# Two attention stages with a shared key: other orders of the items on four engines

## Chip, cores, metric

One core of one Trainium2 chip runs the whole program. The metric is device time in microseconds (us) of one launch; lower is better. Before the change the median of 3 runs is 4288.39 us (4288.26 to 4291.33).

## The reference, cut to what matters

`x` is 32 batches of 256 rows of 256 numbers, `ctx` has the same shape. Two gated layers follow each other; the change touches the cross attention of each, in which all 16 heads share one key and one value of width 16 ("shared key").

```python
def layer0_attention(q, k, v):                    # stage A: q = layernorm(x), k = v = ctx
    qp = (q @ Wq + bq).reshape(b, s, 16, 16).transpose(0, 2, 1, 3)
    kp, vp = k @ Wk + bk, v @ Wv + bv             # one key, one value for all heads
    attn = softmax(einsum('bhqd,bkd->bhqk', qp, kp))
    return merge(einsum('bhqk,bkd->bhqd', attn, vp)) @ Wo + bo
def layer1_attention(q, kv):                      # stage C
    qp = q @ Wq.T
    idx = argmax(einsum('bld,bmd->blm', qp, kv))  # nearest context row of each query row
    mk, mv = split(take_along_axis(kv, idx) @ Wkv.T)
    attn = softmax(einsum('bhld,bmd->bhlm', heads(qp), mk) / 4)
    return merge(einsum('bhlm,bmd->bhld', attn, mv)) @ Wc.T
x = x + tanh(g_xattn[0]) * layer0_attention(layernorm(x), ctx, ctx)
x = x + tanh(g_ffn[0])   * bitlinear_ffn(layernorm(x))               # stage B
x = x + tanh(g_xattn[1]) * layer1_attention(layernorm(x), ctx)
x = x + tanh(g_ffn[1])   * block(layernorm(x))                       # own attention, then four experts
```

## The kernel before

The program runs its stages one behind the other: a load, `mqa("A")`, `bit_ffn`, `mqa("C")`, `mha`, `experts`. The change is in `mqa` alone, which both shared-key stages use. There one step is one batch, 32 steps in all; steps 2 to 27 are a loop of two steps per turn, the others are written out. Each engine runs a program of its own, and semaphores join them. Batches overlap: in step s the stage prepares batch s+2, computes plain scores of batch s+1 (only for the row maxima), transposed scores and exponentials of batch s, and finishes batch s-1.

An engine works strictly in the order of a string of items: `PAIR_PE` (TensorE), `PAIR_ACT` (ScalarE), `PAIR_DVE` (VectorE). A trailing "-" marks an item of the batch before. The items are:

- `x0` to `x7` on TensorE (`both`): two transposed-score tiles of batch s (line 855, then line 863, which adds the negated maxima) and two plain-score tiles of batch s+1 (line 840). ScalarE's `t0` to `t15` (line 591) take the exponentials, VectorE's `s0` to `s15` (line 693) the maxima. Each kind has three PSUM banks, so a tile waits until the tile three before it has been read.
- `NM0`, `NM1-`: GpSimd's `neg_max` splits the maxima in three bf16 parts once `s7` or `s15` is done, TensorE transposes them (line 918), ScalarE evicts them (line 620).
- `v0`, `v1-`: exponentials times values, for half of the heads (line 882), evicted by ScalarE (line 600); `T0`, `T1-`: transposed back (line 899), divided by VectorE (lines 702, 707); `OT-`: transpose of the result (line 775); `PR-`: output projection (line 911), then `post` on VectorE adds it to `x` (line 718) and takes the row statistics (line 721).
- `p0`, `p1`, ...: preparation of batch s+2. `p0` transposes the normalised rows (line 775), `p1` makes the queries (line 801). GpSimd's `split` cuts the queries in a high and a low part; SyncE stores them to DRAM (line 394) and reads them back stacked in 12 loads (line 407), 6 for each half of the heads; the first 6 must have landed before the plain scores of the next step's `x0`. In A `p2` makes key and value; in C `p2` makes the scores for the nearest row (line 811), VectorE's `nearest` finds it, `p3`, `p4`, `p5` gather key and value. `N` on VectorE normalises batch s+3. The words `NM0`, `NM1` in the VectorE strings name nothing that VectorE does.
- GpSimd's own order in a step is fixed in its `step`: `stationary`, `ones` (which waits for `v1-`), `split`, `neg_max` 0, `keys`, `bias` (A only), `neg_max` 1 (which waits for `s15`).

All items with letters v, T, O, P, p, N on TensorE share two PSUM work banks in turn (`number`, `place`): item k may start when item k-2 has been evicted. The bank of each is worked out from the TensorE string.

Of the kernel before, what the change touches and what calls it, by code (L numbers as in the profile page):

```python
# [27 lines left out]
def sl(i, n):  # L28
# [4 lines left out]
F32R = mybir.dt.float32r  # L33
PARTS = ((0, 0), (0, 1), (1, 0))
PAIR_PE = {
    "A": "x0 NM1- v1- x1 p0 T1- x2 p1 x3 OT- x4 p2 x5 NM0 v0 x6 PR- x7 T0",
    "C": "x0 p0 NM1- x1 p1 x2 p2 x3 v1- x4 p4 T1- p3 x5 p5 OT- x6 v0 NM0 PR- x7 T0",
}
PAIR_ACT = {
    "A": "t0 t1 NM1- v1- t2 t3 p0 t4 t5 p1 t6 t7 OT- t8 t9 p2 t10 t11 NM0 v0 t12 t13 t14 t15",  # L40
    "C": "t0 t1 p0 NM1- t2 t3 p1 t4 t5 t6 t7 v1- t8 t9 p4 p3 t10 t11 p5 OT- t12 t13 v0 NM0 t14 t15",
}
PAIR_DVE = {
    "A": "s0 s1 s2 s3 s4 s5 T1- s6 s7 NM0 s8 s9 N p2 s10 s11 s12 s13 PR- s14 s15 NM1 T0",
    "C": "s0 s1 s2 s3 s4 s5 p2 s6 s7 NM0 s8 s9 T1- s10 s11 p5 N s12 s13 PR- s14 s15 NM1 T0",
}


# [5 lines left out]
class Kernel:  # L54
# [154 lines left out]
    def mqa(self, kind):  # L209
# [4 lines left out]
        with ExitStack() as c:  # L214
# [132 lines left out]
            def freed(engine, s, x):  # L347
                k, w = place(s, x)
                engine.wait_ge(free[k], w + 1)

            def known(b, least):
                return not (isinstance(b, int) and b < least)

# [75 lines left out]
            def _(pool):  # L429
# [90 lines left out]
                def prologue():  # L520
# [7 lines left out]
                    neg_max(started(-1), 0)  # L528
                    neg_max(started(-1), 1)

                def step(s):
                    i = s[0]
                    if there(i, "s0"):
                        stationary(at(s, 1))
                        ones(at(s, 1))
                    if there(i, "p0"):
                        split(at(s, 2))
                    if there(i, "s0"):
                        neg_max(s, 0)
                    if there(i, "p0"):  # L540
                        keys(at(s, 2))
                        if not gathered:
                            bias(at(s, 2))
                    if there(i, "NM1"):
                        neg_max(s, 1)

                steps(pool.Fori, prologue, step, lambda s: None)

            @block.scalar
            def _(act):  # L550
                s_ = nc.scalar
                norm_on_scalar(act)
                s_.preload_act_table(ACT.Exp)
                act.wait_ge(w_in, 16 * NW)

                def prep(k, s):
                    x = f"p{k}"
                    b, _, n = at(s, 2)
                    f = filled(act, s, x)
                    w = w_bank[f]  # L560
                    w2 = w.rearrange("p (m s) -> p m s", m=2)
                    if k == 0:
                        s_.activation(XNT[:], w2, ACT.Copy).then_inc(free[f], 1)
                    elif k == 1:
                        if known(b, 2):
                            act.wait_ge(qs_ready, 2 * (b - 1))
                        if gathered:
                            s_.activation(QF[:, n], w2, ACT.Copy, scale=DK ** -0.5).then_inc(free[f], 1)
                        else:
                            s_.activation(QF[:, n, 0], w2[:, 0], ACT.Identity, bias=PB[:, 0:1])  # L570
                            s_.activation(QF[:, n, 1], w2[:, 1], ACT.Identity, bias=PB[:, 1:2]).then_inc(free[f], 1)  # L571
                    elif x == KV_ITEM:
                        if known(b, 2):
                            act.wait_ge(ka_ready, b - 1)
                        if gathered:
                            s_.activation(KF[:, n], w[:, 0:S], ACT.Copy).then_inc(kf_ready, 1)
                        else:
                            s_.activation(KF[:, n], w[:, 0:S], ACT.Identity, bias=PB[:, 2:3]).then_inc(kf_ready, 1)
                    elif k == 3:
                        s_.activation(OHT[:], w_bank_b[f][:, 0:2 * S].rearrange("p (m s) -> p m s", m=2), ACT.Copy).then_inc(free[f], 1)  # L580
                    else:
                        s_.activation(KVP[:], w[:, 0:2 * KVW].rearrange("p (m s) -> p m s", m=2), ACT.Copy).then_inc(free[f], 1)

                def exps(s, t):
                    b, _, n = s
                    act.wait_ge(st_ready, 16 * b + t + 1)
                    if t == 0 and known(b, 1):
                        filled(act, at(s, -1), "v0")
                    if t == 8 and known(b, 1):
                        filled(act, s, "v1-")  # L590
                    s_.activation(EX[:, exp_slot(t)], st_bank[bank(n, t)], ACT.Exp).then_inc(exp_done, 1)  # L591

                def raw_half(s, x):
                    i = s[0]
                    f = filled(act, s, x)
                    if x == "v0" and known(i, 1):
                        filled(act, at(s, -1), "T0")
                    if x == "v1-" and known(i, 2):
                        filled(act, at(s, -1), "T1-")
                    s_.activation(OV[:, int(x[1])], w_bank[f], ACT.Copy).then_inc(free[f], 1)  # L600

                def item(x, s):
                    if not there(s[0], x):
                        return
                    if x[0] == "p":
                        prep(int(x[1]), s)
                    elif x[0] == "t":
                        exps(s, int(x[1:]))
                    elif x[0] == "v":
                        raw_half(s, x)  # L610
                    elif x == "OT-":
                        f = filled(act, s, x)
                        s_.activation(OT[:], w_bank[f].rearrange("p (m s) -> p m s", m=2), ACT.Copy).then_inc(free[f], 1)
                    elif x in ("NM0", "NM1-"):
                        m = int(x[2])
                        b, _, n = at(s, 1 - m)
                        f = filled(act, s, x)
                        if known(b, 2):
                            act.wait_ge(st_ready, 16 * (b - 1))
                        s_.activation(NMT[:, n, m], w_bank_b[f][:, 0:512], ACT.Copy).then_inc(free[f], 1)  # L620

                def prologue():
                    for i in (-2, -1):
                        for k in range(NPREP):
                            if not gathered or k != 2:
                                prep(k, started(i))
                    item("NM0", started(-1))

                def step(s):
                    for x in PAIR_ACT[kind].split():  # L630
                        item(x, s)

                def tail(s):
                    item("v1-", s)
                    item("OT-", s)

                steps(act.Fori, prologue, step, tail)
# [124 lines left out]
            def _(pe):  # L762
# [122 lines left out]
                def item(x, s):  # L885
# [6 lines left out]
                    elif x[0] == "p":  # L892
                        prep(int(x[1]), s)
                    elif x in ("T0", "T1-"):
                        k = int(x[1])
                        freed(pe, s, "v0" if x == "T0" else "v1-")
                        f = use(s, x)
                        for u in range(4):
                            t_ = tr(w_bank[f][:, u * P:(u + 1) * P], OV[:, k, u * P:(u + 1) * P], self.IDF[:])
                        t_.then_inc(full[f], 1)  # L900
                    elif x == "OT-":
                        freed(pe, at(s, -1), "T0")
                        freed(pe, s, "T1-")
                        f = use(s, x)
                        transpose_rows(w_bank[f], O).then_inc(full[f], 1)
                    elif x == "PR-":
                        freed(pe, s, "OT-")
                        f = use(s, x)
                        for t in range(2):
                            for cc in range(DC):  # L910
                                t_ = mm(w_bank[f][:, t * D:(t + 1) * D], OT[:, cc, t * P:(t + 1) * P], Wo[:, cc], start=cc == 0, stop=cc == DC - 1)
                        t_.then_inc(full[f], 1)
                    elif x in ("NM0", "NM1-"):
                        m = int(x[2])
                        pe.wait_ge(nm_step, 8 * at(s, 1 - m)[0] + 4 * m + 4)
                        f = use(s, x)
                        for u in range(4):
                            t_ = tr(w_bank_b[f][:, u * P:(u + 1) * P], NMS[:, m, u, :], self.IDB[:])
                        t_.then_inc(full[f], 1)
# [1621 lines left out]
```

## Time and profile before

| | |
|---|---|
| median of 3 runs | 4288.39 us |
| profiled execution, its time | 4295.33 us |
| profiled execution, its span | 4293.5 us |
| TensorE busy | 3882.2 us, 90% |
| VectorE busy | 2342.1 us, 55% |
| ScalarE busy | 1992.5 us, 46% |
| GpSimd busy | 1007.8 us, 23% |
| mean granted TensorE clock | 0.940 |

The page gives busy time per engine over the span; the windows view gives for any stretch its bounds, its length, the busy us of TensorE (matmuls), its weight loads, VectorE, ScalarE and GpSimd with the count of instructions, then the granted TensorE clock as a share of full speed (1.00 is 2.4 GHz, 0.50 is 1.2 GHz), the DMA share and GB/s; the timeline gives merged instructions with their start, and in brackets how long the engine stood idle before them and who ended that. A busy TensorE is not one at full speed, so the clock column is to be read beside it.

### The profile page before, as it was taken

What the parts mean: (1) busy time and instruction counts of PE and PEld (TensorE: products, weight loads), DVE (VectorE), ACT (ScalarE), POOL (GpSimd) and SP (SyncE); (2) the same over time, 40 slices, a digit from 0 to 9 for tenths busy, and PEclk for the clock granted to TensorE, in tenths of its full rate; (3) what the DMA queues carried; (4) which work ended last, traced back from release to release, by engine and by line L of the source; (5) the groups of instructions that cost most, each with busy time, mean ns of one, the idle gap of its engine ahead of it and who ended that gap; (6) DMA issues with size and microseconds to landing.
All of it is one profiled execution on the core that took longest, in us unless ns stands there. A gap on an engine that the chain in (4) does not pass through costs nothing. (4 is left out here: it accounts for less than half of the span.)

```text
span 4293.5 us, 80917 instructions
## 1 busy us (share of the span) xinstructions
PE 3882.2 (90%) x25940; PEld 2738.1 (64%) x25962; DVE 2342.1 (55%) x5373; ACT 1992.5 (46%) x3548; POOL 1007.8 (23%) x2672
## 2 busy tenths in 40 slices
PE   5999999656669999999979999999899999999999
PEld 3555555344456655556546666666688888888888
DVE  5555555589956666666546666666533333333333
ACT  2555555488835555555535555555423223232232
POOL 2333333100012222222235555555200000000000
PEclk9999999888868999999879999999899999999999
DMA  4222222100011111111100000000201000000000
GB/s 138 69 67 65 69 64 72 39 1 0 0 39 54 58 56 58 55 59 59 42 10 21 20 20 20 20 20 25 91 15 30 15 29 15 15 29 15 29 15 15
DMA packets 150008, 164.20 MB, mean 38 GB/s; under 512 B 18192, under 2 KB 139024, under 8 KB 149904
## 3 DMA queue, kind: packets, MB, share of 16 engines
q1 hardware_dynamic: 149904, 162.85, 11.9%
q8 instruction: 61, 1.00, 0.1%
q14 instruction: 43, 0.35, 0.0%
HBM read 104.06 MB, written 58.72 MB: 38 GB/s over the span
## 5 line engine op out<-in xcount | busy, mean ns | idle before, releaser
L693 DVE TENSOR_REDUCE a_neg_max<-psum 128x2 f32<-128x512 f32 x512 | 329.3, 686 | 236.6 <-PE psum L840 234.1
L693 DVE TENSOR_REDUCE c_neg_max<-psum 128x2 f32<-128x512 f32 x512 | 327.8, 684 | 138.4 <-PE psum L840 135.9
L591 ACT ACTIVATE c_exps<-psum 128x512 f32<-128x512 f32 x512 | 278.0, 595 | 250.8 <-PE psum L863 250.7
L1376 DVE TENSOR_REDUCE d_neg_max<-psum 128x2 f32<-128x256 f32 (+1 forms) x512 | 261.2, 552 | 201.7 <-PE psum L1515 199.5
L591 ACT ACTIVATE a_exps<-psum 128x512 f32<-128x512 f32 x512 | 278.0, 595 | 140.9 <-PE psum L863 140.4
L1277 ACT ACTIVATE d_exps<-psum 128x512 f32<-128x512 f32 (+1 forms) x512 | 223.4, 488 | 227.2 <-PE psum L1542 225.6
L2467 PE MATMUL psum<-e_hidden_l,e_e_l_high 128*128 128x512 f32 x1024 | 320.9, 394 | 0.0
L2408 DVE SCALAR_TENSOR_TENSOR e_y<-psum,wts,e_y 128x192 f32<-128x192 f32 x256 | 107.0, 418 | 246.6 <-PE psum L2486 246.6
L2467 PEld LDWEIGHTS psum<-e_hidden_l,e_e_l_high 128*128 128x128 f32 x1024 | 192.9, 188 | 45.1
L450 POOL TENSOR_TENSOR c_pool_dump<-c_pool_hold 128x1 f32<-128x1 f32 x288 | 56.0, 194 | 648.6 <-PE psum L882 297.7
L1515 PE MATMUL psum<-d_k_by_parity,d_q_high_low 32*128 32x256 f32 (+1 forms) x1536 | 207.8, 374 | 0.0
L1539 PE MATMUL psum<-d_q_by_parity,d_k_stationary 32*128 32x512 f32 (+1 forms) x1536 | 205.2, 370 | 0.0
L2467 PE MATMUL psum<-e_hidden_l,e_e_l_low 128*128 128x512 f32 x512 | 202.0, 394 | 0.0
L2373 DVE CAST e_hidden_l<-e_hidden_f 128x512 fp32r<-128x512 f32 x160 | 70.9, 443 | 235.8 <-ACT e_hidden_f L2271 235.8
L2271 ACT ACTIVATE e_hidden_f<-psum 128x512 f32<-128x512 f32 x160 | 94.6, 599 | 223.4 <-PE psum L2467 223.2
L2486 PE MATMUL psum<-e_out_weights,e_hidden_e_up 128*128 128x192 f32 x1024 | 169.1, 326 | 0.0
L2486 PEld LDWEIGHTS psum<-e_out_weights,e_hidden_e_up 128*128 128x128 f32 x1024 | 166.1, 190 | 0.0
L450 POOL TENSOR_TENSOR a_pool_dump<-a_pool_hold 128x1 f32<-128x1 f32 x288 | 56.4, 196 | 459.1 <-ACT a_q L571 181.1
L2467 PE MATMUL psum<-e_xt,e_e_w_high 128*128 128x512 f32 x512 | 160.5, 394 | 0.0
L882 PE MATMUL psum<-a_exps,a_v_ones 128*32 128x512 f32 x1024 | 158.5, 748 | 0.6 <-issue 0.6
L855 PE MATMUL psum<-c_q_stacked,c_k_stationary 48*128 48x512 f32 x512 | 152.0, 538 | 3.1 <-ACT c_exps L591 1.8
L855 PE MATMUL psum<-a_q_stacked,a_k_stationary 48*128 48x512 f32 x512 | 149.0, 510 | 4.3 <-ACT a_exps L591 3.0
(385 smaller groups left out, 9358.5 us busy)
## 6 DMA issues: line engine op xcount, KB each, us to landing
a_q_stacked<-q_high_low SPq DMA_DIRECT2D x384, 64.0 KB, 2.3
c_q_stacked<-q_high_low SPq DMA_DIRECT2D x384, 64.0 KB, 2.3
q_high_low<-a_q_high_low SPq DMA_DIRECT2D x32, 512.0 KB, 2.7
q_high_low<-c_q_high_low SPq DMA_DIRECT2D x32, 512.0 KB, 2.7
x_all<-in_x_dram SPq DMA_DIRECT2D x4, 2048.0 KB, 16.0
a_ctx<-in_ctx_t_dram SPq DMA_DIRECT2D x32, 256.0 KB, 2.8
c_ctx<-in_ctx_t_dram SPq DMA_DIRECT2D x32, 256.0 KB, 2.8
x_rows<-d_x SPq DMA_DIRECT2D x32, 256.0 KB, 2.2
```

The lines of the kernel that those rows point to most:

```text
L450: g.tensor_tensor(POOL_DUMP[:, k:k + 1], POOL_HOLD[:], POOL_HOLD[:], ALU.add)
L591: s_.activation(EX[:, exp_slot(t)], st_bank[bank(n, t)], ACT.Exp).then_inc(exp_done, 1)
L693: v.tensor_reduce(NM[:, h % 2, :, 2 * e + h // 2, m], sc_bank[bank(n, u)].rearrange("p (t k) -> p t k", t=2), AX.X, ALU.max, negate=True). ...
L855: mm(st_bank[bank(n, u)], KB[rows, n, c * P:(c + 1) * P], QST[rows, n, 4 * m + 2 * h:4 * m + 2 * h + 2].rearrange("p h q -> p (h q)"), sta ...
L882: i = mm(w_bank[f][32 * r:32 * r + 32, :], VP[:, n, k, :], EX[:, 8 * half + 4 * k + r, :], start=k == 0, stop=k == 1)
L1277: s_.activation(EX[:, 4 * m + r, cols], st_bank[bank(n, t)][:, 0:256 if k else 512], ACT.Exp).then_inc(exp_done, 1)
L1376: v.tensor_reduce(NM[:, :, t, r, m], sc_bank[bank(n, u)][:, 0:512 if t else 256].rearrange("p (e k) -> p e k", e=2), AX.X, ALU.max, negate ...
L1515: i = mm(out, QS[rows, n, x, m, t * P:(t + 1) * P], KE[rows, y, m, :, 0:keys], start=False, stop=k == 2, skip_group_check=True)
L1539: mm(out, KT[rows, x, m, c * P:(c + 1) * P], QE[rows, y, m, :, first:S], start=False, stop=False, skip_group_check=True)
L2408: v.scalar_tensor_tensor(Y[:, t, M0:D], ob[m % 2], self.WTS[:, sl(4 * g + t, 1), e], Y[:, t, M0:D], ALU.mult, ALU.add).then_inc(o_used, 1)
L2467: i = mm(ring[at % RING], WT[name][x][:, cc, b * P:(b + 1) * P], rhs, start=cc == 0 and k == 0, stop=cc == chunks[name] - 1 and k == 2)
L2486: i = mm(ob[m % 2], PLAIN[src][:, cc, t * P:(t + 1) * P], WO[name][:, cc], start=cc == 0, stop=cc == 3)
```

## The change

The orders of items in both stages are rewritten. On TensorE the output projection `PR-` moves from between `x6` and `x7` to behind `x7`, and `T0` ahead of `x7`; in A `v1-` comes right behind `x0`, and `NM1-` goes from behind `x0` to behind `x2`; in C `T1-`, `OT-` and `NM0` come later. On VectorE the residual (`PR-`) becomes the last item of a step, behind `s14` and `s15`, and `N` moves forward; in C `nearest` (`p2`) comes behind `s6` instead of `s5`. ScalarE's string follows these. GpSimd's order becomes a string too, `PAIR_POOL`: in A `ones` is last and `split`, `bias` first, in C `ones`, `split`, `neg_max` 0 stand ahead of `stationary`, `keys`. The new `last_of_bank` keeps, of several waits on work banks, only the latest one of each bank. The amount of computation is the same.

```diff
--- before.py
+++ after.py
@@ -33,16 +33,20 @@
 F32R = mybir.dt.float32r
 PARTS = ((0, 0), (0, 1), (1, 0))
 PAIR_PE = {
-    "A": "x0 NM1- v1- x1 p0 T1- x2 p1 x3 OT- x4 p2 x5 NM0 v0 x6 PR- x7 T0",
-    "C": "x0 p0 NM1- x1 p1 x2 p2 x3 v1- x4 p4 T1- p3 x5 p5 OT- x6 v0 NM0 PR- x7 T0",
+    "A": "x0 v1- x1 p0 T1- x2 NM1- p1 x3 p2 x4 OT- x5 v0 x6 NM0 T0 x7 PR-",
+    "C": "x0 p0 NM1- x1 p1 x2 p2 x3 v1- x4 p4 p3 x5 T1- p5 v0 x6 OT- T0 x7 PR- NM0",
 }
 PAIR_ACT = {
-    "A": "t0 t1 NM1- v1- t2 t3 p0 t4 t5 p1 t6 t7 OT- t8 t9 p2 t10 t11 NM0 v0 t12 t13 t14 t15",
-    "C": "t0 t1 p0 NM1- t2 t3 p1 t4 t5 t6 t7 v1- t8 t9 p4 p3 t10 t11 p5 OT- t12 t13 v0 NM0 t14 t15",
+    "A": "t0 v1- t1 t2 p0 t3 t4 NM1- p1 t5 t6 t7 p2 t8 t9 OT- t10 t11 v0 t12 NM0 t13 t14 t15",
+    "C": "t0 p0 t1 NM1- t2 p1 t3 t4 t5 t6 v1- t7 t8 p4 p3 t9 p5 t10 t11 v0 t12 t13 OT- t14 t15 NM0",
 }
 PAIR_DVE = {
-    "A": "s0 s1 s2 s3 s4 s5 T1- s6 s7 NM0 s8 s9 N p2 s10 s11 s12 s13 PR- s14 s15 NM1 T0",
-    "C": "s0 s1 s2 s3 s4 s5 p2 s6 s7 NM0 s8 s9 T1- s10 s11 p5 N s12 s13 PR- s14 s15 NM1 T0",
+    "A": "s0 s1 s2 s3 T1- s4 N s5 s6 s7 s8 s9 p2 s10 s11 s12 s13 T0 s14 s15 PR-",
+    "C": "s0 s1 N s2 s3 s4 s5 s6 p2 s7 s8 s9 T1- p5 s10 s11 s12 s13 T0 s14 s15 PR-",
+}
+PAIR_POOL = {
+    "A": "split bias stationary neg_max0 keys neg_max1 ones",
+    "C": "ones split neg_max0 stationary keys neg_max1",
 }
 
 
@@ -348,6 +352,20 @@
                 k, w = place(s, x)
                 engine.wait_ge(free[k], w + 1)
 
+            def last_of_bank(s, *items):
+
+                i, _, n = s
+                last = {}
+                for x, back in items:
+                    if isinstance(i, int):
+                        if (i - back, x) not in number:
+                            continue
+                        order = number[i - back, x]
+                    else:
+                        order = number[FIRST + (n - back) % 2, x] + 2 * NB * ((n - back) // 2)
+                    last[order % 2] = max(last.get(order % 2, (order, x, back)), (order, x, back))
+                return [(at(s, -back), x) for _, x, back in last.values()]
+
             def known(b, least):
                 return not (isinstance(b, int) and b < least)
 
@@ -528,21 +546,24 @@
                     neg_max(started(-1), 0)
                     neg_max(started(-1), 1)
 
+                def item(x, s):
+                    i = s[0]
+                    if x == "stationary" and there(i, "s0"):
+                        stationary(at(s, 1))
+                    elif x == "ones" and there(i, "s0"):
+                        ones(at(s, 1))
+                    elif x == "split" and there(i, "p0"):
+                        split(at(s, 2))
+                    elif x == "keys" and there(i, "p0"):
+                        keys(at(s, 2))
+                    elif x == "bias" and there(i, "p0"):
+                        bias(at(s, 2))
+                    elif x[:-1] == "neg_max" and there(i, "s0"):
+                        neg_max(s, int(x[-1]))
+
                 def step(s):
-                    i = s[0]
-                    if there(i, "s0"):
-                        stationary(at(s, 1))
-                        ones(at(s, 1))
-                    if there(i, "p0"):
-                        split(at(s, 2))
-                    if there(i, "s0"):
-                        neg_max(s, 0)
-                    if there(i, "p0"):
-                        keys(at(s, 2))
-                        if not gathered:
-                            bias(at(s, 2))
-                    if there(i, "NM1"):
-                        neg_max(s, 1)
+                    for x in PAIR_POOL[kind].split():
+                        item(x, s)
 
                 steps(pool.Fori, prologue, step, lambda s: None)
 
@@ -591,12 +612,9 @@
                     s_.activation(EX[:, exp_slot(t)], st_bank[bank(n, t)], ACT.Exp).then_inc(exp_done, 1)
 
                 def raw_half(s, x):
-                    i = s[0]
-                    f = filled(act, s, x)
-                    if x == "v0" and known(i, 1):
-                        filled(act, at(s, -1), "T0")
-                    if x == "v1-" and known(i, 2):
-                        filled(act, at(s, -1), "T1-")
+                    f = place(s, x)[0]
+                    for source in last_of_bank(s, (x, 0), ("T0" if x == "v0" else "T1-", 1)):
+                        filled(act, *source)
                     s_.activation(OV[:, int(x[1])], w_bank[f], ACT.Copy).then_inc(free[f], 1)
 
                 def item(x, s):
@@ -899,8 +917,9 @@
                             t_ = tr(w_bank[f][:, u * P:(u + 1) * P], OV[:, k, u * P:(u + 1) * P], self.IDF[:])
                         t_.then_inc(full[f], 1)
                     elif x == "OT-":
-                        freed(pe, at(s, -1), "T0")
-                        freed(pe, s, "T1-")
+                        for source in last_of_bank(s, ("T0", 1), ("T1-", 0)):
+                            if place(*source)[0] != place(s, x)[0]:
+                                freed(pe, *source)
                         f = use(s, x)
                         transpose_rows(w_bank[f], O).then_inc(full[f], 1)
                     elif x == "PR-":
```

## Rows read from the trace of the kernel before

**Rows 1.** The page, part 1: busy time of each engine

```profile
PE 3882.2 (90%) x25940; PEld 2738.1 (64%) x25962; DVE 2342.1 (55%) x5373; ACT 1992.5 (46%) x3548; POOL 1007.8 (23%) x2672
```

**Rows 2.** Windows view: steady parts of stages A and C, then own attention

```profile
109.90:742.50 632.60, 589.17 (x3998) 352.33 (x3996) 371.69 (x757) 355.59 (x675) 234.07 (x676) 0.94 0.21 67
1340.90:2078.10 737.20, 692.87 (x4536) 441.26 (x4536) 449.04 (x1053) 377.69 (x703) 198.11 (x648) 0.94 0.18 58
2250.00:2950.00 700.00, 696.73 (x7167) 445.76 (x7158) 437.82 (x997) 391.53 (x840) 399.84 (x901) 1.00 0.06 20
```

**Rows 3.** Windows view of line 911 alone (output projection, 8 matmuls a step)

```profile
109.90:742.50 632.60, 53.84 (x216) 38.81 (x216) 0.94 0.21 67
1340.90:2078.10 737.20, 53.05 (x216) 38.80 (x216) 0.94 0.18 58
```

**Rows 4.** Timeline, TensorE, stage A: start, us, line, tiles, idle before

```profile
322.44 0.66 PE L899 MATMUL psum<-ident_f,a_o_raw 128*128 128x128 f32 x4
...
324.05 0.38 PE L840 MATMUL psum<-a_k_moving,a_q_stacked 48*128 48x256 f32 x1 [0.36 <-DVE a_neg_max L693]
...
326.40 0.39 PE L918 MATMUL psum<-ident_b,a_neg_max_parts 128*128 128x128 bf16 x4 [1.01 <-POOL a_neg_max_parts L518]
326.73 3.10 PE L882 MATMUL psum<-a_exps,a_v_ones 128*32 128x512 f32 x16
329.76 0.80 PE L855 MATMUL psum<-a_q_stacked,a_k_stationary 48*128 48x512 f32 x2
...
333.01 1.99 PE L801 MATMUL psum<-a_xnt,a_wq 128*128 128x256 f32 x8
...
340.24 0.40 PE L918 MATMUL psum<-ident_b,a_neg_max_parts 128*128 128x128 bf16 x4
340.57 1.92 PE L882 MATMUL psum<-a_exps,a_v_ones 128*32 128x512 f32 x16
342.42 0.50 PE L855 MATMUL psum<-a_q_stacked,a_k_stationary 48*128 48x512 f32 x2
...
343.32 1.99 PE L911 MATMUL psum<-a_wo,a_o_t 128*128 128x256 f32 x8
...
346.15 0.66 PE L899 MATMUL psum<-ident_f,a_o_raw 128*128 128x128 f32 x4
```

**Rows 5.** Windows view: the wait of that step, and what follows it

```profile
321.40:326.40 5.00, 3.41 (x21) 1.95 (x21) 4.37 (x10) 2.17 (x4) 1.41 (x8) 1.00 0.28 79
326.40:329.90 3.50, 3.50 (x22) 0.87 (x22) 0.17 (x1) 0.62 (x2) 0.32 (x1) 0.63 0.26 75
```

**Rows 6.** Timeline, TensorE, stage A: output projection one step later

```profile
365.35 1.99 PE L911 MATMUL psum<-a_wo,a_o_t 128*128 128x256 f32 x8
```

**Rows 7.** Timeline, TensorE, one step of stage C, same columns

```profile
1570.79 0.50 PE L855 MATMUL psum<-c_q_stacked,c_k_stationary 48*128 48x512 f32 x2
...
1585.79 0.40 PE L918 MATMUL psum<-ident_b,c_neg_max_parts 128*128 128x128 bf16 x4
1586.74 1.97 PE L911 MATMUL psum<-c_wo,c_o_t 128*128 128x256 f32 x8 [0.56 <-ACT c_o_raw L600]
...
1590.12 0.67 PE L855 MATMUL psum<-c_q_stacked,c_k_stationary 48*128 48x512 f32 x2
...
1593.43 0.41 PE L918 MATMUL psum<-ident_b,c_neg_max_parts 128*128 128x128 bf16 x4 [0.36 <-POOL c_neg_max_parts L518]
```

**Rows 8.** Timeline, VectorE, stage A: the residual and its row statistics

```profile
321.75 0.75 DVE L718 SCALAR_TENSOR_TENSOR x_all<-psum,tanh_gates,x_all 128x512 f32 x1 [0.99 <-PE psum L911]
322.65 0.75 DVE L721 BATCH_NORM_STATS2 row_stats<-x_all  x2
```

**Rows 9.** Timeline, ScalarE, stage C: one eviction of transposed maxima

```profile
1593.88 0.60 ACT L620 ACTIVATE c_neg_max_t<-psum 128x512 bf16<-128x512 bf16 x1
```

**Rows 10.** Timeline, SyncE, stage A: the loads of stacked queries

```profile
341.08 7.85 SPq L407 DMA_DIRECT2D a_q_stacked<-q_high_low  x12
```

**Rows 11.** The page, DMA issues: KB each, us to landing

```profile
a_q_stacked<-q_high_low SPq DMA_DIRECT2D x384, 64.0 KB, 2.3
```

## Prediction, made before the changed kernel had run

> **What bounds the kernel now.** I began with the page: TensorE is busy for 90% of the span, and no other engine for more than 55% [rows 1]. So a change of order can bring time only where TensorE stands idle or runs slowly, and the next question is where that is. The windows view answers it for the two stages that the change touches: TensorE is busy for 589.17 of 632.60 us in A and for 692.87 of 737.20 us in C, at a mean granted clock of 0.94 in both. The attention stage behind them, with like loops and the same banks, is 99.5% busy at 1.00 [rows 2]. To turn stretches into steps I counted line 911, which has 8 matmuls a step: 216 in each stretch are 27 steps [rows 3], so a step takes 632.6 / 27 = 23.43 us in A and 737.2 / 27 = 27.30 us in C.
>
> The timeline of TensorE shows the place of the loss. In A, from the end of `T0` at 323.03 (its start 322.44 and 0.59) to `v1-` at 326.73 there are 3.7 us, in which one `x0` and one transposition run: TensorE waits for VectorE's row maxima, then 1.01 us for GpSimd's split maxima [rows 4]. Both are late because `s14` and `s15` stand behind the residual on VectorE. Right behind this wait `v1-` takes 3.10 us, and `v0` of the same step 1.92 [rows 4]; the windows view shows why: the wait's stretch has TensorE busy for 3.41 of 5.00 us, and the next 3.5 us run at a mean clock of 0.63, between the two levels of 1.2 and 2.4 GHz [rows 5]. C has the same shape (0.36 us idle for GpSimd at the shown `NM1-`), and a second wait of 0.56 us ahead of the projection, because the eviction of `OT-` is queued on ScalarE behind the one of `v0` [rows 7].
>
> **What a step would take with no wait.** The short terms, all from rows 4: a `v` 342.42 - 340.57 = 1.85 us, an `x` 343.32 - 342.42 = 0.90, `NM` 340.57 - 340.24 = 0.33, `T0` 0.59.
> - A: from `x1` at 329.76 to the next `T0` at 346.15 there are 16.4 us in which TensorE hardly waits [rows 4]. Some 0.6 of it is slow clock behind `x1` and short waits (`x1` has 0.80 us for its first two matmuls where the later one has 0.50 [rows 4]; the 0.6 is my estimate), so 15.8. Add `T0` 0.59, `x0` 0.90, `NM1-` 0.33, `v1-` 1.85: 19.45 us.
> - C: from `x2` at 1570.79 to `NM0` at 1585.79 there are 15.0 us, from the projection at 1586.74 to `x0` at 1590.12 another 3.38 [rows 7]. The first holds some 0.5 us of wait, where `x4` needs `s6`, queued behind `nearest` (estimate). The rest of the step is `NM0`, `x0`, `p0` (0.5, by the like transposition `T0`), `NM1-`, `x1` and `p1`, which has 8 matmuls of 256 columns like the projection and so 1.9: 4.9 us. Sum 14.5 + 3.4 + 4.9 = 22.8 us.
>
> The differences to the measured steps are 4.0 and 4.5 us. Of these the half clock is a part that can be priced by itself: the projections at 343.32 and 365.35 are 22.03 us apart [rows 4, 6], in a step without a slow stretch, against a mean of 23.43, so it costs 1.4 us a step on average; the rest is waiting.
>
> **The change part by part.** I walked each engine through its new string, with the durations of before.
> - Residual last on VectorE, `PR-` last (A) or last but one (C) on TensorE. `s14`, `s15` follow `x7` at once, and GpSimd splits the maxima while TensorE is in the 1.9 us projection. `NM1-` now comes after `PR-`, `x0`, and in A `v1-`, `x1`, `p0`, `T1-`, `x2` as well: it waits no more. The residual's two parts (0.75 and 0.75 us, 1.57 with gaps [rows 8]) now stand ahead of `s0` and `s1`. What hides them: `s0` ends about 2.4 us behind the projection's end, and in A the first tile that needs it, in `x1`, comes 3.2 us behind. In C it comes 2.2 to 2.5 us behind. Cover gone, each 0.1 us of lateness is 0.1 us a step.
> - `T0` ahead of `x7`, `OT-` ahead of `T0` in C: `OT-` is evicted (0.6 us) before the projection asks; the 0.56 us wait goes. What is late next: in C `NM0` is now directly ahead of `x0`, whose first line 863 matmul needs its eviction. Line 620 takes 0.60 us [rows 9], and starts some 0.5 behind `NM0`; `x0` hides 0.85 of the 1.1. I charge 0.2 a step, new in C.
> - `nearest` behind `s6`: it no longer holds up `x4`. The 0.5 us goes; `x5` needs `s8` just as it is done: 0 to 0.1.
> - ScalarE takes `v1-` ahead of `t1` in both halves of A; behind the waiting `v1-` are queued `t1`, `t2`, `p0`, for which `x2` and `p1` wait: they come 0.2 us early or more. In C VectorE waits at `p5` for the key, with `s10`, `s11` queued; `x6` needs `s10` and comes 0.5 us after it. Cost 0, bounds 0 and 0.3.
> - GpSimd: `bias` and `stationary` ahead of `neg_max` 0 in A leave `NM0` about 0.9 us; `ones` last is asked for only by `v0`. `split` follows `p1` as before. In C `ones` still waits for `v1-` with `split` behind it. Cost 0.
> - SyncE, the queries' way through DRAM, is not shortened, while the step is. In A `p1` starts at 333.01 and the loads at 341.08 [rows 4, 10], 8.1 us; 6 of 12 loads are issued in 3.4 us (12 in 7.85 [rows 10]) and land 2.3 us later [rows 11]: 13.8 us from `p1` to the last landing. In the new order there are 13.9 us from `p1` to the first plain score of the next `x0`. So it just fits: 0 to 0.4 us a step, I take 0.1. In C it has 1.5 us to spare.
> - `last_of_bank` drops waits that a later one implies: 0.
>
> New steps: A 19.45 + 0.15 = 19.6, C 22.8 + 0.2 = 23.0 us. Over 27 steps: (23.43 - 19.6) x 27 = 103 and (27.30 - 23.0) x 27 = 116. The written-out steps at either end have fewer items and fewer waits; I give them 7 us a stage, about two steps' worth. Together 233 us. The profiled execution took 4295.3 us (span 4293.5), 6.9 above the median, so 4062 for a profiled one and 4055 for the median. The bounds of the small costs (A 19.4 to 20.1, C 22.7 to 23.5) make 4040 to 4085.
>
> **Rivals.**
> 1. The waits go, the half clock stays. For it: some wait of a few tenths remains in each step. Against it: the slow stretch stands right behind the longest wait [rows 4, 5], the short waits in the rest of the step leave the clock up, and the next stage keeps 1.00 at 99.5% busy [rows 2]. Price: 1.4 us a step in A, 1.5 in C, 80 us: 4135. The Trainium skill speaks for this rival: its page "TensorE: Matmul & The Clock Gate" (Part 1: The HAM clock gate) has the half rate as the state of an engine that has been idle; by that, an engine busy for most of the stretch ahead would not have been slowed by the wait, and the fall would stay. Rows 5 speak against it: the clock fell behind a stretch with a third of idleness.
> 2. Part of the expected gain turns into new waits. The two work banks turn in fixed order, and `p1` in A asks for `T1-` freed by VectorE, which has 0.3 us to spare; `v0` asks for `p2`, with 0.1. If these miss by 0.5 us each, each step has 1.0 us more: 54 us, 4109.
> 3. Slower than before: the queries' way becomes the bound. Its place is `x0` of A. If loads landed 4.9 us later than now, because stores and loads of a denser step get in each other's way, `x0` would wait 4.8 us, the clock would fall again (1.4), and a step would take 25.8 us, (25.8 - 23.43) x 27 = 64 us more in A; C, with 1.5 us to spare and 3.4 + 1.5 more, would take 27.9: 16 us more. 4368. It decides from 3.9 us of delay in A, or 2.4 with the fall of the clock. Against it: the landing time is 2.3 us as a median [rows 11], and the DMA share of 0.21 would rise only to 0.25 [rows 2].
>
> **How the numbers follow.** Forecast 0.68, rival 1 0.14, rival 2 0.13, rival 3 0.03; 0.02 for an order that does nothing (the waits stay, by a dependency that I missed). The prediction is the forecast's 4055. The range 4035 to 4140 takes in the forecast's bounds, rival 2 and the middle of rival 1. A measurement of this kernel can tell some 0.2% (8.6 us) from nothing: faster 0.94, same 0.02, slower 0.04.
>
> **What would show it.** In the changed profile: 216 matmuls of line 911's kind span about 530 us in A and 620 in C; the mean clock there is above 0.98; no idle time above 0.3 us ahead of `NM1-` or of the projection; `v1-` and `v0` take 1.9 us both; a wait of 0.2 us in C's `x0` for `NM0`'s eviction. Rival 1 shows as a clock of 0.93 with busy above 98%; rival 2 as idle time at `p1` or `v0`; rival 3 as unexplained idle time ahead of `x0`'s plain scores. I am wrong if TensorE is still idle for more than 3% of those stretches.

## Result and profile after

The changed kernel takes 4077.18 us (median of 4 runs, 4075.66 to 4082.63), beside 4288.33 us for the kernel before on the same chip: a ratio of 0.9509, 95% interval 0.9492 to 0.9525. The forecast was 4055 us with a range of 4035 to 4140. The profiled execution took 4082.63 us, its span is 4080.8 us. The page's first part, busy time of each engine:

```profile
PE 3747.1 (92%) x25962; PEld 2690.2 (66%) x25962; DVE 2370.0 (58%) x5373; ACT 1969.4 (48%) x3548; POOL 996.0 (24%) x2672
```

The windows view of the steady parts of A and C and of the attention stage behind them, the counterpart of [rows 2] (bounds, length, busy us of TensorE, weight loads, VectorE, ScalarE, GpSimd, then clock, DMA share, GB/s):

```profile
110.90:633.00 522.10, 522.00 (x3998) 335.27 (x3996) 369.82 (x757) 347.01 (x676) 226.56 (x675) 1.00 0.26 82
1215.60:1871.80 656.20, 631.75 (x4538) 414.91 (x4536) 475.31 (x1055) 366.37 (x702) 196.51 (x648) 1.00 0.21 65
2035.00:2735.00 700.00, 696.84 (x7154) 445.89 (x7154) 440.24 (x1002) 391.71 (x840) 398.04 (x896) 1.00 0.06 20
```

And the same for line 930, the output projection, which was line 911 [rows 3]:

```profile
110.90:633.00 522.10, 53.84 (x216) 38.80 (x216) 1.00 0.26 82
1215.60:1871.80 656.20, 53.84 (x216) 38.81 (x216) 1.00 0.21 65
```

216 matmuls are 27 steps again. A step of A went from 23.43 to 522.1 / 27 = 19.34 us, with TensorE busy for 522.00 of 522.10 us at a clock of 1.00; the waits view of the steady part of A is empty. A step of C went from 27.30 to 656.2 / 27 = 24.30 us, also at 1.00, but TensorE is busy for only 96.3% of it. Over the 27 steps that is 110.5 us in A and 81.0 us in C. The other 21.2 of the 212.7 us between the spans are about 26 us outside these parts up to C's last projection, nearly all in the written-out steps, less 4.8 us that were lost behind it (last paragraph of the account below).

One step of A on TensorE, the counterpart of [rows 4]. The idle times in brackets are absent, and the first `v` takes 1.92 us as the second does:

```profile
401.21 1.99 PE L930 MATMUL psum<-a_wo,a_o_t 128*128 128x256 f32 x8
403.14 0.50 PE L873 MATMUL psum<-a_q_stacked,a_k_stationary 48*128 48x512 f32 x2
...
404.04 1.92 PE L900 MATMUL psum<-a_exps,a_v_ones 128*32 128x512 f32 x16
405.89 0.50 PE L873 MATMUL psum<-a_q_stacked,a_k_stationary 48*128 48x512 f32 x2
...
408.71 0.40 PE L937 MATMUL psum<-ident_b,a_neg_max_parts 128*128 128x128 bf16 x4
...
416.11 1.92 PE L900 MATMUL psum<-a_exps,a_v_ones 128*32 128x512 f32 x16
```

In C a wait is left that the kernel before did not have, the first of the two rows. The waits of TensorE there (engine, line, who ended them: us in total, times, longest), first:

```profile
PE psum L833 <- DVE c_onehot L702: 17.0, 27, 0.7
PE psum L858 <- DVE c_neg_max L711: 6.0, 28, 0.2
```

The step around the longest of these, on TensorE's timeline:

```profile
1521.09 1.25 PE L837 MATMUL psum<-c_wkv,c_ctx 128*128 128x144 f32 x8
1522.96 0.40 PE L833 MATMUL psum<-ident_b,c_onehot 128*128 128x128 bf16 x4 [0.63 <-DVE c_onehot L702]
1523.29 0.50 PE L873 MATMUL psum<-c_q_stacked,c_k_stationary 48*128 48x512 f32 x2
```

`p4` (line 837) starts at 1521.09 and takes 1.08 us where nothing is in the way; `p3` (line 833) starts 1.87 us behind it. It waits for the one-hot rows of `nearest`. VectorE's timeline at that time, from the end of `nearest` on:

```profile
1520.66 0.22 DVE L699 CAST c_ixf<-c_ix 128x2 f32<-128x2 uint32 x1
1520.92 1.99 DVE L702 TENSOR_SCALAR c_onehot<-c_iota,c_ixf 128x256 bf16<-128x256 f32 x2
1522.83 1.88 DVE L711 TENSOR_REDUCE c_neg_max<-psum 128x2 f32<-128x512 f32 x3
```

GpSimd's timeline at the same time:

```profile
1520.80 0.61 POOL L490 CAST c_q_high_low<-c_q 128x512 fp32r<-128x512 f32 x1
1521.49 1.27 POOL L492 TENSOR_TENSOR c_q_high_low<-c_q,c_q_high_low 128x512 fp32r<-128x512 f32 x1
```

The two one-hot operations on VectorE, which take 0.62 us together where nothing is in the way, take 1.99 us, from 1520.92 to 1522.91, and GpSimd's `split` runs from 1520.80 to 1522.76. One by one (shortest, median and longest in ns, first and last start):

```profile
L702 DVE TENSOR_SCALAR c_onehot<-c_iota,c_ixf x2: 634/1032/1429, 1520.9 to 1521.5; 128x256 bf16<-128x256 f32 x2
```

So the first ends 0.14 us behind GpSimd's cast, and the second 0.15 us behind its subtraction. The Trainium skill has a rule for this, in "SBUF — State Buffer" (Who interferes with whom): copies, casts and `tensor_scalar` of VectorE can take the pair of SBUF ports that it shares with GpSimd, and whichever of the two engines comes second is blocked for a whole instruction. The rows agree in time and place; whether the overlap is the cause, c_split_first and c_split_late show.

### The profile page after: what moved, and what is told of

It is laid out like the page before. It is cut to its first block and busy times, and to the rows that moved or that the text cites. A ratio compares the mean times of both kernels' runs of the same rounds, so it can differ in the third digit from the quotient of the medians.

```text
span 4080.8 us, 80798 instructions
## 1 busy us (share of the span) xinstructions
PE 3747.1 (92%) x25962; PEld 2690.2 (66%) x25962; DVE 2370.0 (58%) x5373; ACT 1969.4 (48%) x3548; POOL 996.0 (24%) x2672
## 5 line engine op out<-in xcount | busy, mean ns | idle before, releaser
L1163 POOL TENSOR_TENSOR d_pool_dump<-d_pool_hold 128x1 f32<-128x1 f32 x320 | 61.5, 192 | 367.7 <-PE psum L1561 141.2
L1558 PEld LDWEIGHTS psum<-d_q_by_parity,d_k_stationary 32*128 32x128 f32 x1536 | 117.8, 186 | 47.5 <-issue 36.2
```

The costliest lines, as they stand in the source:

```text
L1558: mm(out, KT[rows, x, m, c * P:(c + 1) * P], QE[rows, y, m, :, first:S], start=False, stop=False, skip_group_check=True)
```

## Experiments

Each kernel is the changed one with the edit shown. Step lengths are from the starts of the output projections in the timeline (27 steps of the steady part), as above. The chips of these runs differ: the kernel before took 4296.67 us (median) beside the first four, 4296.29 us and 4295.14 us beside the others, so step lengths are the safer comparison, and a time of one run is no more than a check on them.

### Both stages apart: only_a

```diff
 # PAIR_PE, PAIR_ACT, PAIR_DVE: "C" as in the kernel before
-    "C": "ones split neg_max0 stationary keys neg_max1",
+    "C": "stationary ones split neg_max0 keys neg_max1",
```

> Stage A has the new orders, stage C those of before. If the two stages add up, this keeps the 110 us that the steady part of A gave in the changed kernel and its ends (12 us): 4166 us, and C stays at 27.3 us a step with its half clock. By the prediction's own sum it would be 4178. A rival, that the gain in C depends on the state in which A leaves the chip (or the reverse), would show as a C step other than 27.3 us.

Measured: 4167.81 us, ratio to before 0.9704 (0.9687 to 0.9720). Its windows:

```profile
1214.60:1950.00 735.40, 690.90 (x4536) 439.22 (x4536) 448.68 (x1053) 378.46 (x703) 198.16 (x648) 0.94 0.18 58
111.20:633.00 521.80, 521.80 (x3999) 335.24 (x3997) 369.57 (x757) 347.28 (x676) 227.42 (x675) 1.00 0.25 82
```

The A step is 19.33 us, the C step 27.24 us at a clock of 0.94, as in the kernel before. So the stages add up: A is worth 3.0% of the time and C the other 1.9 of 4.9.

### The one-hot pair and GpSimd's split: c_split_first, c_split_late

```diff
 # c_split_first
-    "C": "ones split neg_max0 stationary keys neg_max1",
+    "C": "split ones neg_max0 stationary keys neg_max1",
```

> Changed kernel, with GpSimd's split ahead of ones in C. Theory one: the one-hot pair on VectorE (line 702) takes 1.99 us instead of 0.62 because GpSimd's split runs beside it; the split now starts with p1's eviction, 5 us earlier, the pair is back at 0.6 us, the waits ahead of p3 (0.8) and in x5 (0.4) go, and a C step falls from 24.3 to 23.1 us: 4045. Theory two: the pair is slow by itself in its new place behind s6, or the waits are the lateness of nearest as such; then nothing changes: 4077.

```diff
 # c_split_late
-    "C": "ones split neg_max0 stationary keys neg_max1",
+    "C": "neg_max0 ones split stationary keys neg_max1",
```

> Changed kernel, with GpSimd's ones and split behind neg_max 0 in C, so behind s7 and the one-hot pair. Theory one (GpSimd beside it) expects the pair at 0.6 us here too, though everything on GpSimd is later, not earlier. The split ends 3.5 us later; the queries' way through DRAM (2.8 us for the store, 3.4 for six loads to be issued, 2.3 to land) then ends about 2 us behind the first plain score of the next x0: a wait of 2 us in x0, C step 25.1 us if the clock holds, 26.6 if it falls, whole 4100 to 4140. If the queries' way did not matter, the step would be 23.1 us.

The one-hot operations (groups of instructions by line in the steady part of C: count, busy us, mean ns of one) of the kernel before, where it is line 684:

```profile
L684 DVE TENSOR_SCALAR c_onehot<-c_iota,c_ixf 128x256 bf16<-128x256 f32 x54 | 16.6, 350 | 1.0
```

Of the changed kernel:

```profile
L702 DVE TENSOR_SCALAR c_onehot<-c_iota,c_ixf 128x256 bf16<-128x256 f32 x54 | 53.8, 1034 | 0.9
```

Of c_split_first (from 1215 to 1870 us, 28 steps):

```profile
L702 DVE TENSOR_SCALAR c_onehot<-c_iota,c_ixf 128x256 bf16<-128x256 f32 x56 | 17.3, 350 | 1.0
```

Of c_split_late (the same stretch):

```profile
L702 DVE TENSOR_SCALAR c_onehot<-c_iota,c_ixf 128x256 bf16<-128x256 f32 x56 | 17.2, 350 | 1.0
```

Whether `split` is moved ahead or behind, one operation falls from 1034 ns to the 350 ns of before, so it is not its place behind `s6` and not lateness as such. In c_split_first the wait ahead of `p3` is gone, and TensorE is busy for 99.7% of C:

```profile
1213.80:1831.50 617.70, 616.02 (x4538) 411.87 (x4536) 436.46 (x1053) 363.58 (x702) 198.60 (x648) 1.00 0.21 69
```

That is 617.7 / 27 = 22.88 us a step, 1.42 less than in the changed kernel and 0.12 below the 23.0 of the prediction. The whole takes 4038.15 us, 0.9400 of the kernel before (0.9385 to 0.9416), against 0.9509: this is the fastest kernel of the study, by one word moved in a string. I had expected 1.2 us a step, with 0.4 of it in `x5`, which the traces put at 0.6. The collision is shown by two placements; that a pair of ports is what the two engines meet on was not tried by itself.

c_split_late took 4061.58 us (one run), C step 23.40 us (one of the 27 takes 25.89, with a wait of 1.6 us and a mean clock of 0.93). Its extra 0.5 us a step over c_split_first is, by the wait that comes in 26 of its 27 steps, the queries' way through DRAM, at the place that the prediction had named, `x0`. The waits view of TensorE has it:

```profile
PE psum L858 <- DMA c_q_stacked<-q_high_low: 15.8, 26, 1.6
```

In the timeline it stands ahead of line 858, the first plain score:

```profile
1504.12 0.50 PE L873 MATMUL psum<-c_q_stacked,c_k_stationary 48*128 48x512 f32 x2
1505.07 0.65 PE L858 MATMUL psum<-c_k_moving,c_q_stacked 48*128 48x256 f32 x4 [0.46 <-DMA c_q_stacked<-q_high_low]
```

SyncE's timeline, the store and the 12 loads:

```profile
1497.73 0.34 SPq L412 DMA_DIRECT2D q_high_low<-c_q_high_low  x1
1500.51 5.82 SPq L425 DMA_DIRECT2D c_q_stacked<-q_high_low  x12
```

My expectation of 2 us was too long: the 12 loads are issued in 5.8 us here, not in 7.85 [rows 10]. That row holds, besides the issues, waits of SyncE for the last transposed scores, and I had taken it for issue time alone; in the changed kernel's A a row of six loads takes 2.65 us, where the prediction had 3.4. The waits view of SyncE in the kernel before, A, 300 to 700 us, has them:

```profile
SPq L407 <- PE psum L863: 37.6, 17, 2.4
```

So rival 3 had a real mechanism, with more slack than I gave it.

### Parts of the change in A: a_residual_last, a_residual_early, a_pool_before

```diff
 # a_residual_last: only T0, PR- moved on TensorE and VectorE
-    "A": "x0 v1- x1 p0 T1- x2 NM1- p1 x3 p2 x4 OT- x5 v0 x6 NM0 T0 x7 PR-",
+    "A": "x0 NM1- v1- x1 p0 T1- x2 p1 x3 OT- x4 p2 x5 NM0 v0 x6 T0 x7 PR-",
-    "A": "s0 s1 s2 s3 T1- s4 N s5 s6 s7 s8 s9 p2 s10 s11 s12 s13 T0 s14 s15 PR-",
+    "A": "s0 s1 s2 s3 s4 s5 T1- s6 s7 s8 s9 N p2 s10 s11 s12 s13 T0 s14 s15 PR-",
 # ScalarE and GpSimd in A as in the kernel before
```

> Changed kernel, but in A only the residual is put last (PR- behind x7 and T0 ahead of it on TensorE, T0 s14 s15 PR- on VectorE); NM1- stays behind x0, v1- behind that, ScalarE and GpSimd keep the orders of before. Theory one: this alone removes the wait, since GpSimd's 1.7 us are hidden by the projection's 1.9 us and x0's 0.9: at most 0.3 us of wait at NM1-, full clock, A step 19.3 to 19.7 us. Theory two: NM1- behind x2 is what removes it: about 1 us of wait at NM1- stays, the clock falls behind it, A step 21 to 22 us.

```diff
 # a_residual_early
-    "A": "x0 v1- x1 p0 T1- x2 NM1- p1 x3 p2 x4 OT- x5 v0 x6 NM0 T0 x7 PR-",
+    "A": "x0 v1- x1 p0 T1- x2 NM1- p1 x3 p2 x4 OT- x5 v0 x6 NM0 PR- x7 T0",
-    "A": "s0 s1 s2 s3 T1- s4 N s5 s6 s7 s8 s9 p2 s10 s11 s12 s13 T0 s14 s15 PR-",
+    "A": "s0 s1 s2 s3 T1- s4 N s5 s6 s7 s8 s9 p2 s10 s11 s12 s13 PR- s14 s15 T0",
```

> Changed kernel, but in A the residual goes back: PR- ahead of x7 and T0 behind it on TensorE, PR- s14 s15 T0 on VectorE; NM1- stays behind x2. Theory one (the residual ahead of s14, s15 is the wait): NM1- no longer waits, but x0 and x1 do, for s14, s15 and s0, by 1 to 1.5 us together: A step 20.4 to 20.9 us at full clock, 4110 to 4125 in all, and about 1.4 us a step more where the clock falls. Theory two (NM1- behind x2 is enough): 19.4 us a step, 4080.

Both are between: A steps of 20.21 us (a_residual_last, 4110.94 us, one run) and 20.48 us (a_residual_early, 4112.30 us, one run), both at a mean clock of 1.00. The waits view shows one wait in each, the one that the other kernel lacks. For a_residual_last it is:

```profile
PE psum L937 <- POOL a_neg_max_parts L536: 9.3, 26, 0.4
```

For a_residual_early:

```profile
PE psum L858 <- DVE a_neg_max L711: 7.7, 26, 0.4
```

In every second step of a_residual_early the stall shows in two pieces in `x0`, 0.37 and 0.22 us, and `x0` takes 2.29 us in all, from 418.02 to `v1-` at 420.31, instead of 0.90 (in the other steps no wait is shown, but `x0` still takes 1.5):

```profile
418.02 0.67 PE L873 MATMUL psum<-a_q_stacked,a_k_stationary 48*128 48x512 f32 x2
419.05 0.38 PE L858 MATMUL psum<-a_k_moving,a_q_stacked 48*128 48x256 f32 x1 [0.37 <-DVE a_neg_max L711]
419.65 0.50 PE L858 MATMUL psum<-a_k_moving,a_q_stacked 48*128 48x256 f32 x3 [0.22 <-DVE a_neg_max L711]
...
420.31 1.92 PE L900 MATMUL psum<-a_exps,a_v_ones 128*32 128x512 f32 x16
```

Neither theory took all: the residual last alone brings 3.2 of the 4.1 us. a_residual_early brings 2.95, and it holds not only the move of `NM1-` but all the other new orders of A (`v1-`, `T1-`, `N`, ScalarE, GpSimd), so how much of the 2.95 is the move of `NM1-` was not tested. Each kernel takes away one of two neighbouring waits, and with either the clock is back at 1.00: in all 27 steps of a_residual_last, in 26 of a_residual_early. The one that is not, its windows view:

```profile
496.36:518.70 22.34, 21.75 (x151) 12.99 (x149) 13.63 (x29) 12.86 (x26) 8.45 (x26) 0.92 0.22 71
```

a_residual_last is 0.5 us above my upper end. In its step from 396.52 on, the wait at `NM1-` is 0.4 us, not 0.3, `x7` takes 1.06 us where the changed kernel's takes 0.90, and `NM1-` and `NM0` take 0.33 us ahead of a `v` where the changed kernel's take 0.24 ahead of `p1` and `T0`. Why `x7` is longer was not tested.

```diff
 # a_pool_before
-    "A": "split bias stationary neg_max0 keys neg_max1 ones",
+    "A": "stationary ones split neg_max0 keys bias neg_max1",
```

> Changed kernel with GpSimd's order of before in A. By the walk through the strings nothing that TensorE waits for depends on it (NM0, the keys and the query split all have slack): A step 19.3 us, 4077. If GpSimd's new order were needed, a wait would show at NM0 or NM1-, of up to 1.3 us (bias).

19.34 us a step, 4079.28 us (one run): GpSimd's new order in A is worth nothing, as expected.

### The place of nearest: c_nearest_s5

```diff
 # on top of c_split_first
-    "C": "s0 s1 N s2 s3 s4 s5 s6 p2 s7 s8 s9 T1- p5 s10 s11 s12 s13 T0 s14 s15 PR-",
+    "C": "s0 s1 N s2 s3 s4 s5 p2 s6 s7 s8 s9 T1- p5 s10 s11 s12 s13 T0 s14 s15 PR-",
```

> The kernel of c_split_first with nearest back behind s5 on VectorE in C. The step of the prediction that gave 0.5 us for moving it: x4 needs s6, which then ends behind nearest; a wait of 0.2 to 0.5 us in x4, C step 23.1 to 23.4 us instead of 22.9, 4045 to 4052. If the place of nearest does not matter: 22.9 us, 4038.

The C step is 23.32 us against 22.88 (629.5 us for 27 steps), the whole 4052.50 us (one run): `nearest` behind `s6` is worth 0.44 us a step, and the prediction had 0.5.

### How long a wait brings the half clock: a_maxima_late, a_maxima_later, a_maxima_latest

```diff
 # on top of a_residual_last; range(12, 22) and range(12, 28) in the other two
+                    if m == 1 and not gathered:
+                        for k in range(12, 18):
+                            hold(k)
```

> The kernel of a_residual_last with six small extra operations of GpSimd (into columns that nobody reads) ahead of its split of the maxima for NM1- in A, some 0.8 us a step. The wait at NM1- grows from 0.4 to about 1.2 us. If a wait costs only its own length, the A step is 20.2 + 0.8 = 21.0 us at a clock of 1.00. If a wait of this size also brings the half clock, as in the kernel before, the mean clock of A is 0.94 and the step 22.2 to 22.6 us.

> As a_maxima_late, with ten small extra operations of GpSimd instead of six. The wait at NM1- grows from 1.2 to about 1.8 us. If the wait costs only its length: A step 21.6 us at a clock of 1.00. If the half clock comes with it: 22.5 to 23.3 us.

> As a_maxima_late, with sixteen extra operations. The wait at NM1- is about 2.5 us, as long as the two waits of the kernel before together (2.3 us beyond the work in x0 and NM1-). Theory: it was the size of the two waits together that brought the half clock, so here the clock of A falls to about 0.94 and the step is 22.4 + 1.4 = 23.8 us. Rival: the fall in the kernel before had another cause than idle time (which work stands behind the wait, or the waits on VectorE); then the clock stays at 1.00 and the step is 22.4 us.

The wait at `NM1-` (total, times, longest) and the windows view of the steady part of A, for six, ten and sixteen extra operations in turn. Six, waits and then windows:

```profile
PE psum L940 <- POOL a_neg_max_parts L539: 32.2, 26, 1.3
```

```profile
115.00:683.50 568.50, 535.19 (x3992) 341.08 (x3992) 371.20 (x755) 355.30 (x675) 257.87 (x837) 1.00 0.23 75
```

Ten:

```profile
PE psum L940 <- POOL a_neg_max_parts L539: 46.9, 26, 1.8
```

```profile
115.50:700.00 584.50, 537.64 (x3798) 330.60 (x3796) 354.27 (x721) 337.96 (x643) 257.22 (x898) 0.95 0.22 69
```

Sixteen:

```profile
PE psum L940 <- POOL a_neg_max_parts L539: 66.5, 25, 2.7
```

```profile
115.50:730.00 614.50, 545.33 (x3794) 332.10 (x3790) 353.60 (x719) 336.83 (x639) 279.76 (x1052) 0.93 0.21 66
```

The windows of the last two are not whole numbers of steps; by the starts of the projections the steps are 21.08, 22.69 and 23.91 us, the whole runs 4130.04, 4175.95 and 4224.70 us (one run each). With a wait of 0.4 or of 32.2 / 26 = 1.2 us the clock of A is 1.00 in all 27 steps, and the wait costs its own length: 20.21, then 21.08 us. With 1.8 us the mean is 0.95: the clock falls in 17 of 27 steps, which take 23.2 to 23.4 us, and the others take 21.5 to 21.7. With 66.5 / 25 = 2.7 us it falls in all 27, which take 23.8 to 24.1 us. So idle time alone, at the place where the kernel before had it, brings the fall, and the fall costs the difference between the two kinds of step with ten operations, 1.7 us.

The length of the wait does not settle it, though. In A of the kernel before the steps take turns: one has a single wait at `NM1-`, mostly of 1.54 us, the next has three, of 0.36, 0.22 and 1.02 us as in [rows 4]. The clock fell in 23 of 27 steps, in steps of both kinds, so more often than with 1.8 us here. Two of its steps with the same single wait, the wait of each and then the windows view:

```profile
350.05 0.40 PE L918 MATMUL psum<-ident_b,a_neg_max_parts 128*128 128x128 bf16 x4 [1.54 <-POOL a_neg_max_parts L518]
395.60 0.61 PE L918 MATMUL psum<-ident_b,a_neg_max_parts 128*128 128x128 bf16 x4 [1.54 <-POOL a_neg_max_parts L518]
```

```profile
343.32:365.35 22.03, 20.39 (x150) 12.77 (x148) 13.82 (x29) 13.16 (x25) 8.70 (x25) 1.00 0.22 71
388.87:412.52 23.65, 22.01 (x150) 13.06 (x149) 13.82 (x29) 13.16 (x25) 8.69 (x25) 0.93 0.23 66
```

In C of the kernel before it fell in all 27 steps, though no wait there is longer than 0.96 us:

```profile
1566.07 0.40 PE L918 MATMUL psum<-ident_b,c_neg_max_parts 128*128 128x128 bf16 x4 [0.95 <-POOL c_neg_max_parts L518]
```

```profile
1559.37:1586.74 27.37, 25.62 (x168) 16.33 (x169) 16.66 (x39) 14.04 (x27) 7.38 (x24) 0.94 0.17 57
```

And the one step that fell in a_residual_early has the same waits of 0.37 and 0.22 us as twelve that did not fall. What else decides is open.

## Why the prediction was right, and where it missed

**What bounds the kernel, and where the loss was.** Right. TensorE's waits behind `T0` came from `s14` and `s15` behind the residual; a_residual_last and a_residual_early show the one wait going with the residual's place, the other with `NM1-` behind `x2` and the other new orders. By its own sign of being wrong, TensorE idle for more than 3% of the stretches, the prediction holds in A (0.1 of 522.1 us) and fails in C (24.5 of 656.2 us, 3.7%), though not in both taken together (2.1%).

**A.** Forecast 19.6 us a step, measured 19.34. The sum without a wait, 19.45, was itself 0.1 too high, and the 0.15 that I charged for the loads of the queries and for short waits did not arise. The steady part gave 110.5 us where I had 103. Its written-out steps gave more too: the first projection of A starts 1 us later than before and the last 122.6 us earlier, so they gave 12 us where I had 7.

**C.** Here one step of the prediction failed. It forecast 23.0 us a step and got 24.30, so 81 us instead of 116. The step that failed is the line on GpSimd: "In C `ones` still waits for `v1-` with `split` behind it. Cost 0." I had looked at what each engine's items wait for, and at nothing that runs beside them. Since `v1-` and `nearest` now come at the same time, the split runs beside the one-hot pair. That costs 1.37 us on VectorE. TensorE waits 0.8 us ahead of `p3`, and `x5`, which needs `s8`, takes 1.54 us (1523.29 to `T1-` at 1524.83) instead of 0.90, so 0.6 more; the walk had `s8` ready just in time. Together that is the 1.42 us which c_split_first takes away. What it leaves, 22.88 against 23.0 forecast, agrees in part by luck: `x0` takes 1.08 us and `x1` 1.06 or 1.33 in turn, together 0.5 us above 0.90 each, where the prediction charged 0.2, so its sum without a wait, 22.8, was 0.4 too long.

**The total.** That it is only 22 us off 4055 is in part luck too. C's steady part gave 35 us less than forecast; A's steady part (7.5) and the time outside both (26 for 14) gave 20 more, and 4.8 were lost behind C.

**The other terms in C.** `nearest` behind `s6`: 0.44 against 0.5. The wait in `x0` for `NM0`'s eviction, charged with 0.2, is there: in the changed kernel `x0` (1509.47) takes 1.08 us where an `x` takes 0.90. `s0` comes later than the walk had it: VectorE starts the residual 2.28 us behind the start of the projection, and `s0` ends at 1511.95, 2.8 us behind the projection's end where the prediction had 2.4. In that step `x1` takes 1.33 us instead of 0.90.

**Rivals.** Rival 1, a half clock that stays, did not come: 1.00 in both stages. For it the prediction named the Trainium skill's "TensorE: Matmul & The Clock Gate" (Part 1: The HAM clock gate), by which the half rate belongs to an engine that has been idle. The traces go against the reading that an engine busy most of the time is not slowed: in a_maxima_latest the clock fell in all 27 steps, though TensorE never stood still for more than 2.7 us at a time, and in C of the kernel before in all 27, with no wait above 0.96 us. Here the measurement decides. Rival 2 was the kind of miss that happened, a new wait in place of an old one, but at another place than the two that I named: neither `p1` nor `v0` waits in A. It was priced at 54 us; the real one is (24.30 - 22.88) x 27 = 38 us. Rival 3 did not come: no wait is shown in the steady part of A, and in C, where `split` starts 3.6 us later in the step in c_split_late than in the changed kernel, the queries cost 0.5 us a step.

**Outside the two stages.** From C's last projection to the end it takes 4.8 us more than before (4080.8 - 1939.93 against 4293.5 - 2157.46), in code that is unchanged. Nearly all of it lies in one late step of the own-attention stage, which takes 21.3 us where it took 17.4: from 868 to 880 us behind that projection the mean clock is 0.59, where the kernel before has 1.00. In c_split_first the same stretch to the end takes 2136.5 us, as before, and the other three runs of the changed kernel are 5 to 7 us shorter than the profiled one. So I take it for a fall of the clock in this one execution; no run was made for it.

## What to carry to other kernels

Where engines work from fixed orders, the last work of a step on a helper engine (here residual and statistics) should stand behind whatever the bottleneck engine asks for first in the next step. Walk the new order for waits, and then a second time for what runs beside what: a VectorE operation from SBUF to SBUF beside a long GpSimd operation took three times its time here, and a chain through it lost a third of that stage's gain. A wait of the bottleneck engine costs its own length, and the fall of the clock on top, 1.7 us here, in each step where one follows. Which steps those are has to be read from the trace and not from the wait's length: 1.2 us in every step brought none, waits of at most 0.96 us in another stage brought one in every step. Removing one of two neighbouring waits can give back the clock for both; it did in all but one of 54 steps.

## What the runs showed of the hardware

- With one wait a step at the same place of A, the clock fell in 0 of 27 steps at 1.2 us, 17 at 1.8 us and 27 at 2.7 us. With 1.8 us a step with the fall took 1.7 us more than one without.
- The same waits can end either way: in the kernel before, a step with one wait of 1.54 us kept 1.00 and others with it had 0.93; in C it fell in all 27 steps with no wait above 0.96 us; in a_residual_early in one of 13 steps with waits of 0.37 and 0.22 us.
- The one-hot pair on VectorE took 0.62 us alone and 1.99 us beside GpSimd's cast and subtraction, which themselves kept their 0.61 and 1.27 us. Each of the two ended some 0.15 us behind the GpSimd operation beside it.
- SyncE issued 12 loads of 64 KB in 5.8 us in c_split_late, where the waits view shows no wait for TensorE among them.
